# Retention scores as one block-diagonal product of four heads, in place of products on half the rows

**Profiler page.** One profiled execution on the slowest core, in us unless ns is written; L12 is line 12 of the kernel. 1 busy time (PEld: TensorE's weight loads), 2 busy tenths in 40 slices (PEclk: granted clock), 3 DMA queues, 4 the chain that ended last, 5 costly groups with the idle time before them and its releaser, 6 DMA issues.

```text
span 256.8 us, 5045 instructions
## 1 busy us (share of the span) xinstructions
PE 246.6 (96%) x1928; PEld 232.7 (91%) x1928; DVE 163.5 (64%) x344; ACT 113.7 (44%) x233; POOL 134.4 (52%) x157
## 2 busy tenths in 40 slices
PE   7779899999999999999999999999999989999995
PEld 7666767999999999999999999999999979999995
DVE  3466789988767767458684785477356655544522
ACT  2446564371554435563356175160754235413320
POOL 2299993150729534854437276552754337744250
PEclk9999999999999999999999999999999999999999
DMA  5999240001000010010003000010002200010011
GB/s 161 339 396 376 73 163 20 4 3 41 1 3 0 4 41 0 3 41 4 0 13 112 0 3 0 4 25 18 0 1 56 70 3 25 15 43 0 3 41 41
DMA packets 11614, 13.77 MB, mean 54 GB/s; under 512 B 1476, under 2 KB 9924, under 8 KB 11336
## 3 DMA queue, kind: packets, MB, share of 16 engines
q1 hardware_dynamic: 11592, 13.47, 16.3%
HBM read 9.65 MB, written 2.11 MB: 46 GB/s over the span
## 4 chain that ended last, share of the span: by engine, by line
PE 82%; DMA 5%; SPq 4%; DVE 4%; POOL 3%; issue 1%; ACT 0%; DVEq 0%; ACTq 0%
PE pu L369 35%; PE pacc L369 16%; PE pheads L369 7%; PE pa L369 6%; DMA xres<-x 5%; PE pb L369 3%; PE pheads L376 3%; PE pheads L520 2%; PE pheads L481 2%; PE pheads L522 2%; PE pb L456 1%; PE pstate L369 1%; PE pa L376 1%; DVE xn L746 1%; POOL fly L952 1%
## 5 line engine op out<-in xcount | busy, mean ns | idle before, releaser
L369 PE MATMUL pu<-h_hi,w_hi 128*128 128x256 f32 x256 | 73.3, 286 | 0.0
L369 PE MATMUL pu<-h_hi,w_lo 128*128 128x256 f32 x256 | 72.4, 283 | 0.0
L369 PE MATMUL pu<-h_lo,w_hi 128*128 128x256 f32 x256 | 72.4, 283 | 0.0
L981 POOL TENSOR_TENSOR hid_lo<-hid,hid_hi 128x512 fp32r<-128x512 f32 x31 | 40.1, 1297 | 40.8 <-ACT hid_hi L914 40.7
L369 PEld LDWEIGHTS pu<-h_hi,w_hi 128*128 128x128 f32 x256 | 49.1, 192 | 0.7
L369 PEld LDWEIGHTS pu<-h_lo,w_hi 128*128 128x128 f32 x256 | 49.1, 192 | 0.2
L369 PEld LDWEIGHTS pu<-h_hi,w_lo 128*128 128x128 f32 x256 | 49.0, 192 | 0.0
L909 ACT ACTIVATE silu<-pu 128x512 f32<-128x512 f32 x32 | 18.9, 592 | 41.1 <-PE pu L369 41.0
L369 PE MATMUL pacc<-w_hi,hid_hi 128*128 128x256 f32 x120 | 35.1, 293 | 0.1
L757 DVE TENSOR_TENSOR hid<-silu,pu 128x512 f32<-128x512 f32 x32 | 21.8, 683 | 19.7 <-ACT silu L909 7.5
L369 PE MATMUL pacc<-w_hi,hid_lo 128*128 128x256 f32 x120 | 33.9, 283 | 0.0
(11 more groups left out here) (148 smaller groups left out, 584.3 us busy)
## 6 DMA issues: line engine op xcount, KB each, us to landing
raw<-w SPq DMA_DIRECT2D x4, 512.0 KB, 9.8
out<-xres SPq DMA_DIRECT2D x7, 256.0 KB, 2.4
xres<-x SPq DMA_DIRECT2D x1, 1536.0 KB, 13.7
qb<-qkt SPq DMA_DIRECT2D x24, 64.0 KB, 2.0
raw_w<-w SPq DMA_DIRECT2D x1, 1024.0 KB, 8.0
wmod_sb<-wmod SPq DMA_DIRECT2D x1, 1024.0 KB, 9.6
gates<-gate_dram SPq DMA_DIRECT2D x1, 1024.0 KB
xres<-x SPq DMA_DIRECT2D x2, 256.0 KB, 4.3
```

The costliest lines, as they stand in the source:

```text
L369: mm = pe.matmul(ps, a, c, start=start and n == 0, stop=stop and n == len(ops) - 1, skip_group_check=True)
L981: pool.tensor_tensor(hid_lo[:, k % 2], hid32[:, k % 2], hid_hi[:, k % 2].bitcast(F32), ALU.subtract).then_inc(p_hid.sem, 1)
```

**Starting point.**

| what | value |
|---|---|
| time, median of 3 (lowest to highest) | 260.16 us (259.22 to 261.49) |
| the profiled execution: its own time / its span | 258.86 us / 256.8 us |
| granted TensorE clock | 1.00 |
| TensorE (PE) busy | 246.6 us, 96% of the span, 1928 products |
| VectorE (DVE) busy | 163.5 us, 64% |
| ScalarE (ACT) busy | 113.7 us, 44% |
| GpSimd (POOL) busy | 134.4 us, 52% |
| chain that ended last | PE 82%, DMA 5%, SPq 4%, DVE 4%, POOL 3% |
| VectorE memset of `qb` (128x1024) at the start | 0.912 us |
| VectorE mask of the scores (128x512), 16 of them | mean 683 ns |

**Reference program.**

```python
h = layernorm(x) * (1 + ca) + sa
q, k = rope(h @ Wq.T), rope(h @ Wk.T)          # 4 heads of 32
v, g = h @ Wv.T, silu(h @ Wg.T)                # 4 heads of 64
# by chunks of tokens; the kernel takes chunks of 128 and puts the decay into q and k
attn = einsum("bhid,bhjd->bhij", q_i, k_i) * dmask        # the scores
o = einsum("bhij,bhjv->bhiv", attn, v_i) + (q_i @ S) * g_in
S = S * g_C + k_i.T @ v_i
x = x + ga * ((groupnorm(o) * gnorm_w * g) @ Wo.T)
h = layernorm(x) * (1 + cb) + sb
x = x + gb * (fwht(silu(h @ W1.T) * (h @ W3.T)) @ W2.T)
```

**Change tried.** For units 2 to 7 `qb` gets a place for each of four heads, a block diagonal of 128 rows by 512 columns. A tile's scores are three products of 128 rows and 512 columns into a bank of their own, and each tile is signalled as soon as its three products are issued; the mask and the output of a tile wait for that tile alone. The zeros of the larger `qb` are set in three memsets on VectorE, the third (`0:blank`, a step of VectorE's list between `1:sc.1` and `0:w13.2`) after the scores of unit 1, because this part of `qb` now shares its place with `qb32` of the light units. Room for it comes from laying `zeros` over half of `xn2`. The orders of the engines' lists are otherwise the same.

```diff
-        zeros = sb("zeros", [P, 2 * P], F32R)
...
-        qb32 = sb("qb32", [P, 2, 2, P])
-        qb = sb("qb", [P, 2, 2, 2, P], F32R)
+        with ExitStack() as scope:
+            qb32 = sb("qb32", [P, 2, 2, P], scope=scope)
+        qb = sb("qb", [P, 2, 2, HEADS, P], F32R)
...
-        yo, tmp, xn2 = (sb(n, [P, 2, D]) for n in ("yo", "tmp", "xn2"))
+        yo, tmp = (sb(n, [P, 2, D]) for n in ("yo", "tmp"))
+        with ExitStack() as scope:
+            sb("gate_rows", [P, D], scope=scope)
+            zeros = sb("zeros", [P, 2 * P], F32R, scope=scope)
+        xn2 = sb("xn2", [P, 2, D])
...
-        t_s, t_kv, d_s, a_s, p_s = (sem(n) for n in "t_s t_kv d_s a_s p_s".split())
+        t_kv, d_s, a_s, p_s = (sem(n) for n in "t_kv d_s a_s p_s".split())
+        t_s, d_blank = sem("t_s", 2), sem("d_blank")
...
-                    sp.wait_ge(t_s.sem, t_s.after(u - 1))
+                    sp.wait_ge(t_s.sem, t_s.after(u - 1, 1))
                     after(sp, qkt_read(u))
                     if u == LIGHT:
                         sp.wait_ge(d_zero.sem, 1)
+                        sp.wait_ge(d_blank.sem, 1)
                     for h in range(HEADS):
                         rows = slice(h * DK, (h + 1) * DK)
                         if u < LIGHT:
                             sp.dma_start(qb32[rows, :, h % 2, :], qkt32[rows, buf, 0, :, 0]).then_inc(s_qb.sem, 16)
                             continue
-                        sp.dma_start(qb[rows, :, :, h % 2, :].rearrange("p e t i -> p (e t) i").bitcast(F32),
+                        sp.dma_start(qb[rows, :, :, h, :].rearrange("p e t i -> p (e t) i").bitcast(F32),
...
+                        mm.then_inc(t_s.sem, 2)
+                        return
+                    for j in range(2):
+                        for n, (a, c) in enumerate(((0, 0), (0, 1), (1, 0))):
+                            mm = pe.matmul(pz[j][:, :], qkt[:, buf, a, j, 1], qb[:, c, j].rearrange("p h i -> p (h i)"),
+                                           start=(n == 0), stop=(n == 2))
                         mm.then_inc(t_s.sem, 1)
-                        return
-                    for j in range(2):
-                        for n, (a, c) in enumerate(((0, 0), (0, 1), (1, 0))):
-                            for g in range(2):
-                                rows = slice(g * 2 * DK, (g + 1) * 2 * DK)
-                                mm = pe.matmul(pz[g][:, j * 2 * P:(j + 1) * 2 * P], qkt[rows, buf, a, j, 1],
-                                               qb[rows, c, j].rearrange("p h i -> p (h i)"), start=(n == 0),
-                                               stop=(n == 2), skip_group_check=True)
-                    mm.then_inc(t_s.sem, 1)
...
-                    pe.wait_ge(d_p.sem, d_p.after(u, 1))
+                    pe.wait_ge(d_p.sem, d_p.after(u, k if u >= LIGHT else 1))
...
-            dve.memset(qb[:].bitcast(F32), 0.0).then_inc(d_zero.sem, 1)
+            dve.memset(qb[:, 1].bitcast(F32), 0.0)
+            dve.memset(qb[:, 0, 1].bitcast(F32), 0.0).then_inc(d_zero.sem, 1)
...
-                    dve.wait_ge(t_s.sem, t_s.after(u))
+                    if u >= LIGHT:
+                        dve.wait_ge(t_s.sem, t_s.after(u, k))
+                        dve.tensor_tensor(p32[:, k], pz[k].rearrange("p (h i) -> p h i", h=HEADS),
+                                          causal.unsqueeze(1).to_broadcast([P, HEADS, P]), ALU.mult).then_inc(d_p.sem, 1)
+                        return
+                    dve.wait_ge(t_s.sem, t_s.after(u, 1))
...
+                elif kind == "blank":
+                    dve.wait_ge(t_s.sem, t_s.after(LIGHT - 1, 1))
+                    dve.memset(qb[:, 0, 0].bitcast(F32), 0.0).then_inc(d_blank.sem, 1)
```

More of the change, by code:

```diff
@@ L478, in step @@
                         for n, (a, c) in enumerate(((0, 0), (0, 1), (1, 0))):
-                            for g in range(2):
-                                rows = slice(g * 2 * DK, (g + 1) * 2 * DK)
-                                mm = pe.matmul(pz[g][:, j * 2 * P:(j + 1) * 2 * P], qkt[rows, buf, a, j, 1],
-                                               qb[rows, c, j].rearrange("p h i -> p (h i)"), start=(n == 0),
-                                               stop=(n == 2), skip_group_check=True)
-                    mm.then_inc(t_s.sem, 1)
+                            mm = pe.matmul(pz[j][:, :], qkt[:, buf, a, j, 1], qb[:, c, j].rearrange("p h i -> p (h i)"),
+                                           start=(n == 0), stop=(n == 2))
+                        mm.then_inc(t_s.sem, 1)
                 elif kind == "st" and t < TILES - 1:
```

**Predicted.** The prediction took TensorE as the limit where the change acts: 260.2 us plus 6 x 0.28 = 1.7 us, with the earlier mask and extra memset at nothing, gave 261.9 us. It predicted 261.8 us, range 260.3 to 263.2 us.

**After the run.** Change in run time: +0.92%.

The changed kernel takes 262.56 us (median of 10 runs, 261.21 to 264.06); the kernel before took 260.06 us in the same comparison (10 runs). The ratio is 1.0092, with a 95% interval of 1.0066 to 1.0118: 1.7 to 3.1 us slower.

A forecast was written before the change was run, and what follows sets the result against it.

The forecast's parts named there:

- Two half-row products overlap: In the scores of units 2 to 7, two half-row products on different row halves overlap; the twelve take 0.91 us.
- 0.28 us more per unit, not 0.48: TensorE around each unit's scores: 1.62 us between unchanged neighbours against 1.34 us; the products alone would give 0.48 us.
- What TensorE gets more reaches the end: TensorE, 60 to 225 us: one recorded wait of 0.9 us, so added products reach the end undiminished, 1.7 us over units 2 to 7.
- The earlier tile is worth nothing: Tile 0 can be masked after about 0.7 us in place of 0.91 us; TensorE hardly waits for that chain, so nothing.
- The extra memset lies long before unit 2's scores and counts as nothing: VectorE's memset after unit 1's scores, and unit 2's transfer waiting for it, come long before unit 2's scores: counted as nothing.

**Why the prediction was right, and where it was small.**

**The main cause.** The change swaps twelve half-row products of 256 columns, which run two at a time, for six full-row products of 512 columns, which don't; twice the columns go through TensorE one after the other. From the last full-row product before the scores to the second after them that is 1.62 us in place of 1.34 us in a unit, 1.76 us over the six units, and TensorE is the limit there. With the half-row products put back into the otherwise changed kernel the time was 260.71 us against 262.56 us, and with the 512 columns cut to 256 it was 259.18 us. Outside the products the traces show a further 0.5 to 0.7 us: a memset that makes TensorE late, and a slower end.

**"Two half-row products overlap."** Right, and shown. Leaving out the products of heads 2 and 3 from the kernel before changed nothing (260.41 us, ratio 1.0000). Issuing six of one half and then six of the other cost 1.9 us. The page "TensorEngine Tiling (Array Packing)" of the Trainium skill, section "Key Properties", says that different tiles of the array can execute their products in parallel. These two runs agree with it.

**"0.28 us more per unit, not 0.48."** Right: the prediction took the price between neighbours that don't change, so that the switches into and out of the half rows were in it. Before the change these neighbours stood 0.21 and 0.22 us from the scores and from each other, where full-row products stand 0.12 us apart; the wide products join at 0.12 and 0.11 us. The section "Key Properties" of "TensorEngine Tiling (Array Packing)" in the Trainium skill says that a change of the tiling mode drains TensorE. The wider gaps agree with it. Five of the six units lost 0.28 or 0.29 us and one, with transposes behind its scores, 0.34 us: 1.76 us for a forecast of 1.7 us.

**"What TensorE gets more reaches the end."** Right for the products. The two traces show a loss of 2.0 us from unit 2's scores to the end, 1.85 us of it around the scores (with 0.09 us for the place of the first milestone) and the rest behind the last product. The one wait of 0.9 us of TensorE between 60 and 230 us was there before and after.

**"The earlier tile is worth nothing."** Right: with both tiles awaited again the changed kernel took 262.44 us, its own time. VectorE was still busy with other work when the first tile was ready, or TensorE had products to issue while it waited.

**"The extra memset lies long before unit 2's scores and counts as nothing."** This step failed. The memset of 0.48 us after unit 1's scores delays VectorE's list, and with it the output of unit 1 that TensorE transposes before unit 2's scores. Counted from unit 1's scores, unit 2's start about 0.3 to 0.4 us later in all four traced kernels that have this memset than in the four that don't. That something lies early doesn't make it free: what counts is the next thing that TensorE gets from this engine.

**What the prediction didn't have.** The last transfers of the output land later with the new places in memory: from TensorE's last product to the end it is 3.1 us in the changed kernel, against 2.9 us before. The cause is open.

**The sum.** 261.8 us were forecast, with a range of 260.3 to 263.2 us, and 262.56 us measured. As a difference, 1.7 us were forecast and 2.5 us measured, with an interval of 1.7 to 3.1 us. The traces give 1.76 us for the products, 0.3 to 0.4 us for the memset and 0.2 to 0.3 us at the end, 2.2 to 2.5 us in all. With the new places, memsets and transfers but the half-row products the kernel took 0.6 us more than the kernel before by its ratio (interval from 0 to 1.1 us), which fits the last two. Whether the longer memset at the start (0.91 and 0.48 us in place of 0.91 us) costs something as well is not settled: unit 1's scores start at 44.4 us in two traced kernels with the old memset and at 46.0 and 46.4 us in two others, and between 45.1 and 47.2 us in the four with the new ones.

**What to carry to other kernels.**

Filling all rows of TensorE with a block diagonal is no gain in itself when half-row products already run in pairs: count the columns that go through one after the other, 256 per pair against 512 for the block diagonal. Price such a swap between two neighbours that don't change, so that the gaps at both ends are in it; the products alone, from first to first behind them, would have given 0.48 us for 0.28 us. Where the next steps have other work in between, an earlier signal for half of a result buys nothing. And follow every small step that a change adds to another engine's list down to the next result that the limiting engine takes from it: here 0.48 us on VectorE came out as about 0.3 us of the whole.

**What the hardware showed beside that.**

Order mattered less than expected. Three products of one half followed by three of the other overlapped as well as strictly alternating ones (0.91 us for twelve in both), and their starts came in pairs 0.01 us apart from the first pair on. If the products started in the order of the list, the first two would both be of heads 0 and 1, and with these heads alone the first two starts were 0.22 us apart. So products of the other half seem to start beside earlier ones of the first; the records of the products don't say which of the twelve each is, so this is inferred. With six and six the overlap was in part: three of the twelve started within 0.01 us of another, and the twelve took 1.25 us, where twelve one after the other at 0.12 us would take 1.44 us.

Half-row products without partners are slower than full-row ones of as many columns. Six of 64 rows by 256 columns took 1.34 us from neighbour to neighbour; six of 128 rows by 256 columns took 1.01 us around unit 3's scores and 0.96 us around unit 2's. The products themselves follow each other after 0.12 us in both. The difference of 0.3 to 0.4 us lies in four steps of about 0.2 us in place of 0.12 us: into the scores, from the first half-row product to the next, out of the scores, and from the first full-row product to the second.

The granted clock came and went by itself in the first 30 us. From 10 to 20 us it was 0.75 in the execution profiled with one half only and 0.74 in the one with six and six, both with memory laid out as before, and 1.00 with three and three. Of the kernel before, 16 of 31 executions had a mean clock below 0.99, and the time didn't follow it (260.21 us on average, against 260.23 us at 0.999 or more).
